# Gated delta attention in a decoder on eight cores: blocks copied and scores turned in another order, and another order in the first and last passes

### Which function is being tuned?

```
mixed = hidden_states @ W_qkv                       # 3 x 16 heads x 128
xc = conv_general_dilated(mixed^T, conv_w)          # 4 taps, causal, one filter per feature
q, k, v = split(silu(xc^T));  q = l2norm(q) * 128**-0.5;  k = l2norm(k)
beta = sigmoid(hidden_states @ W_b)
g = -exp(A_log) * softplus(hidden_states @ W_a + dt_bias)
def step(S, (q_t, k_t, v_t, g_t, b_t)):             # scan over the positions
    S = S * exp(g_t)
    delta = (v_t - k_t @ S) * b_t
    S = S + outer(k_t, delta)
    return S, q_t @ S
o = o * silu(hidden_states @ W_z);  o = o * rsqrt(mean(o*o) + eps) * norm_weight
return o @ W_out
```

### What was edited?

On ScalarE the copy of the new blocks, and with it the second values' tap and the second turn of the keys, go ahead of the silu of the first values. On TensorE the product that turns the scores goes behind the queries and the gates, and queries and gates move to the passes with odd `a` and odd `n`. In the first three passes the gram of a pair is made in the next pass, behind the first half of that pass's keys (on VectorE its sums and scaling too), and ScalarE and VectorE begin both halves of pass 0 before the decay sums; the own decay sums go to pass 1. In the last four passes, which have no keys, the values' products are spread, one of their four contraction steps at each of eight places. No operation is added or dropped.

```diff
-            act_keys, act_values = (Steps(sem(f"act_{n}"), [f"{m}_{s}" for s in range(S) for m in ("tap", "silu")]) for n in ("keys", "values"))
+            act_keys, act_values = Steps(sem("act_keys"), ["tap_0", "silu_0", "tap_1", "silu_1"]), Steps(sem("act_values"), ["tap_0", "tap_1", "silu_0", "silu_1"])
...
                 def own_queries(h):
 
-                    pe.wait_ge(*dve_keys.now(2 * h, "tap3_0"))
-                    pe.wait_ge(*dve_values.now(2 * h - SOLVED, "tap3_0"))
+                    pe.wait_ge(*dve_keys.now(2 * h + 1, "tap3_0"))
+                    pe.wait_ge(*dve_values.now(2 * h + 1 - SOLVED, "tap3_0"))
...
@@ TensorE, a pass @@
-                    k_products(0, 0, 1)
+                    def products(*which):
+                        for name, s, *steps in which:
+                            if name == "k" and has(a):
+                                project_k(a, s, steps)
+                            if name == "v" and has(n):
+                                project_v(n, s, steps)
+
+                    tail = it >= PAIRS
+                    products(("v", 0, 0) if tail else ("k", 0, 0, 1))
                     if has(r):
                         turn_v(r, 0)
-                    k_products(0, 2, 3)
+                    products(("v", 0, 1) if tail else ("k", 0, 2, 3))
                     if it == 0:
                         turn_gates()
-                    if it % 2 == 1 and has(a):
-                        norms(a // 2)
+                    if has(a - 1) and a - 1 < SOLVED:
+                        gram(a - 1)
+                    if it % 2 == 0 and has(a - 1):
+                        norms(a // 2 - 1)
                     if has(r):
                         grow(r, 0)
-                    k_products(1, 0, 1)
+                    products(("v", 0, 2) if tail else ("k", 1, 0, 1))
...
-                    if has(a):
+                    if has(a) and a >= SOLVED:
                         gram(a)
-                    v_products(1, 0, 1)
+                    products(("v", 1, 2) if tail else ("v", 1, 0, 1))
                     if has(n):
                         blocks_left(n)
                     if has(r):
                         recall(r, 3)
-                    v_products(1, 2, 3)
+                    products(("v", 1, 3) if tail else ("v", 1, 2, 3))
                     if has(n):
                         blocks_new(n)
                         turn_k(n, 1)
                     if has(r):
                         grow(r, 3)
+                    if has(a) and a % 2 == 1:
+                        own_queries(a // 2)
+                    if has(n) and n % 2 == 1:
+                        own_gates(n // 2)
                     if has(n):
                         own_turned(n)
-                    if has(a) and a % 2 == 0:
-                        own_queries(a // 2)
-                    if has(n) and n % 2 == 0:
-                        own_gates(n // 2)
-                    if has(n):
                         products_forward(n)
                         products_backward(n)
-                    if it == 0:
+                    if it == 1:
                         own_decay_sums()
@@ ScalarE, a pass @@
                     if has(n):
-                        silu_v(n, 0)
                         tap_v(n, 1)
                         blocks_new(n)
                         turned_k(n, 1)
+                        silu_v(n, 0)
                         silu_v(n, 1)
-                    if has(a) and a % 2 == 0:
+                    if has(a) and a % 2 == 1:
                         tap_q(a // 2)
@@ VectorE, a pass @@
+                    if has(a - 1) and a - 1 < SOLVED:
+                        gram_sums(a - 1)
+                        scaled_gram(a - 1)
                     if 0 < a < PAIRS:
                         taps_k(a, 0)
...
-                    if has(a):
+                    if has(a) and a >= SOLVED:
                         gram_sums(a)
                         scaled_gram(a)
```

More of the change, by code:

```diff
@@ L1394, in bank_free @@
                     if s == 0:
-                        pe.wait_ge(*dve_query.now(min((it - 1) // 2, H - 1), "tap3"))
-                        pe.wait_ge(*act_gate.now((it - 1 - SOLVED) // 2, "z"))
+                        pe.wait_ge(*dve_query.now(min(it // 2, H) - 1, "tap3"))
+                        pe.wait_ge(*act_gate.now((it - 1 - SOLVED - 1) // 2, "z"))
                 def project_k(i, s, steps):
@@ L1455, in norms @@
                     pe.wait_ge(*act_pre.now(0, "decays"))
-                    pe.wait_ge(*act_product.now(2 * h - SOLVED, "backward"))
+                    pe.wait_ge(*act_product.now(2 * h + 1 - SOLVED, "backward"))
                     for t in range(OWN_TILES):
@@ L1482, in own_scores @@
                     pe.wait_ge(*act_product.now(i - 1, "backward"))
-                    pe.wait_ge(*dve_query.now(min((i + SOLVED - 1) // 2, H - 1), "norms"))
+                    pe.wait_ge(*dve_query.now(min((i + SOLVED) // 2, H) - 1, "norms"))
                     for s in range(S):
@@ L1565, in own_gates @@
                 def own_gates(h):
-                    pe.wait_ge(*dve_values.now(2 * h, "tap3_0"))
+                    pe.wait_ge(*dve_values.now(2 * h + 1, "tap3_0"))
                     for t in range(OWN_TILES):
@@ L1577, in _ @@
                     a, n, r = it, it - SOLVED, it - SOLVED - 1
-                    def k_products(s, *steps):
-                        if has(a):
-                            project_k(a, s, steps)
-                    def v_products(s, *steps):
-                        if has(n):
-                            project_v(n, s, steps)
-                    k_products(0, 0, 1)
+                    def products(*which):
[6 more added lines that the diff above has]
+                    products(("v", 0, 0) if tail else ("k", 0, 0, 1))
                     if has(r):
                         turn_v(r, 0)
-                    k_products(0, 2, 3)
+                    products(("v", 0, 1) if tail else ("k", 0, 2, 3))
                     if it == 0:
                         turn_gates()
-                    if it % 2 == 1 and has(a):
-                        norms(a // 2)
+                    if has(a - 1) and a - 1 < SOLVED:
+                        gram(a - 1)
+                    if it % 2 == 0 and has(a - 1):
+                        norms(a // 2 - 1)
                     if has(r):
                         grow(r, 0)
-                    k_products(1, 0, 1)
+                    products(("v", 0, 2) if tail else ("k", 1, 0, 1))
                     if has(r):
@@ L1600, in _ @@
                         recall(r, 1)
-                    k_products(1, 2, 3)
+                    products(("v", 0, 3) if tail else ("k", 1, 2, 3))
                     if it == 0:
@@ L1607, in _ @@
                         own_scores(n)
-                    v_products(0, 0, 1)
+                    products(("v", 1, 0) if tail else ("v", 0, 0, 1))
                     if has(r):
                         recall(r, 2)
-                    v_products(0, 2, 3)
+                    products(("v", 1, 1) if tail else ("v", 0, 2, 3))
                     if has(n):
@@ L1794, in _ @@
                 tap_k(0, 0)
+                silu_k(0, 0)
+                tap_k(0, 1)
                 decay_sums()
@@ L1797, in _ @@
                     a, n, r = it, it - SOLVED, it - SOLVED - 1
-                    if it == 1:
+                    if it == 2:
                         own_decay_sums()
@@ L1803, in _ @@
                         turned_v(r, 0)
-                    if has(a):
-                        if a:
-                            tap_k(a, 0)
+                    if 0 < a < PAIRS:
+                        tap_k(a, 0)
                     if has(r):
@@ L1809, in _ @@
                         out(r, 6)
-                    if has(a):
+                    if 0 < a < PAIRS:
                         silu_k(a, 0)
                         tap_k(a, 1)
+                    if has(a):
                         silu_k(a, 1)
@@ L2082, in _ @@
                 taps_k(0, 0)
+                taps_k(0, 1)
                 decay_sums()
@@ L2088, in _ @@
                         reaches(r, LAST)
+                    if has(a - 1) and a - 1 < SOLVED:
+                        gram_sums(a - 1)
+                        scaled_gram(a - 1)
                     if 0 < a < PAIRS:
                         taps_k(a, 0)
-                    if it % 2 == 1 and has(a):
-                        query_norms(a // 2)
+                    if it % 2 == 0 and has(a - 1):
+                        query_norms(a // 2 - 1)
                     if has(r):
```

### What did one profiled run look like?

One profiled execution on the slowest core, in us unless ns is written; L12 is line 12 of the kernel. 1 busy time (PEld: TensorE's weight loads), 2 busy tenths in 40 slices (PEclk: granted clock), 3 DMA queues, 4 the chain that ended last, 5 costly groups with the idle time before them and its releaser, 6 DMA issues. The chain is left out here.

```text
span 2159.7 us, 40201 instructions; the slowest of 8 cores (2141.1 to 2159.7 us)
## 1 busy us (share of the span) xinstructions
PE 1803.9 (84%) x12352; PEld 1021.7 (47%) x12352; DVE 1113.6 (52%) x2419; ACT 803.3 (37%) x1663; POOL 614.1 (28%) x1325
## 2 busy tenths in 40 slices
PE   8999969888567675779999999999999999886874
PEld 3444424433233333345555555555555555554552
DVE  0554366667556653335555655545555555433136
ACT  1111126755556663223343333333333443333111
POOL 1101101111044431353345433444334454320000
PEclk9999989998888987889999999989999999976987
DMA  7000024001000001112112112121121211103700
GB/s 221 20 20 0 0 74 151 30 30 30 24 1 1 1 1 53 27 33 46 24 42 45 38 33 45 23 44 40 31 45 23 44 43 22 32 11 121 235 0 10
DMA packets 142943, 92.78 MB, mean 43 GB/s; under 512 B 110224, under 2 KB 119568, under 8 KB 141456
## 3 DMA queue, kind: packets, MB, share of 16 engines
q1 hardware_dynamic: 141008, 80.50, 14.5%
q10 hardware_dynamic: 1728, 9.71, 1.5%
HBM read 80.75 MB, written 8.91 MB: 42 GB/s over the span
## 5 line engine op out<-in xcount | busy, mean ns | idle before, releaser
L1420 PE MATMUL bank<-da_x_t,da_value_weights 128*128 128x512 f32 x512 | 260.1, 632 | 0.0
L1405 PE MATMUL bank<-da_x_t,da_key_weights 128*128 128x512 f32 x512 | 253.2, 621 | 3.1 <-DVE da_conv_q L2037 3.1
L1889 POOL TENSOR_TENSOR da_outer_product<-da_blocks_inv,da_blocks_in 128x126 f32<-128x126 f32 (+22 forms) x496 | 173.9, 351 | 180.5 <-DMA da_blocks_in<-da_grams 111.7
L1893 POOL TENSOR_TENSOR da_blocks_inv<-da_blocks_inv,da_outer_product 128x126 f32<-128x126 f32 (+22 forms) x496 | 183.5, 370 | 75.1 <-POOL da_outer_product L1889 6.0
L1970 DVE SCALAR_TENSOR_TENSOR da_conv<-bank,da_taps,da_conv 128x511 f32<-128x511 f32 (+2 forms) x192 | 143.4, 747 | 60.8 <-ACT da_conv L1706 47.1
L1963 DVE SCALAR_TENSOR_TENSOR da_conv<-bank,da_taps,da_conv 128x511 f32<-128x511 f32 (+2 forms) x192 | 143.3, 746 | 36.7 <-ACT da_conv L1693 23.4
L1405 PEld LDWEIGHTS bank<-da_x_t,da_key_weights 128*128 128x128 f32 x512 | 89.4, 193 | 82.1 <-issue 78.1
L1862 POOL TENSOR_TENSOR da_roots<-da_eps_sums,columns 128x8 f32<-128x8 f32 x32 | 52.5, 1640 | 260.9 <-DVE da_eps_sums L1992 260.9
L1420 PEld LDWEIGHTS bank<-da_x_t,da_value_weights 128*128 128x128 f32 x512 | 88.8, 193 | 72.7 <-issue 63.9
L2056 DVE SCALAR_TENSOR_TENSOR da_state<-da_state,da_decay_end,bank 128x128 f32<-128x128 f32 x192 | 57.8, 342 | 114.1 <-PE bank L1530 114.1
L542 ACT ACTIVATE xa_probs<-bank,xa_neg_max 128x512 f32<-128x512 f32 x128 | 87.1, 685 | 77.9 <-DVE xa_neg_max L626 74.8
(11 more groups left out here) (351 smaller groups left out, 3544.4 us busy)
## 6 DMA issues: line engine op xcount, KB each, us to landing
da_key_weights<-qkvz_dram SPq DMA_DIRECT2D x16, 512.0 KB, 4.3
da_value_weights<-qkvz_dram SPq DMA_DIRECT2D x16, 512.0 KB, 4.0
da_blocks_in<-da_grams SPq DMA_DIRECT2D x32, 256.0 KB, 3.9
raw<-gate_t_dram ACTq DMA_DIRECT2D x4, 1408.0 KB, 15.5
x_tok<-x_dram SPq DMA_DIRECT2D x1, 4096.0 KB, 27.5
xa_ctx_tok<-ctx_dram SPq DMA_DIRECT2D x16, 256.0 KB, 2.9
xa_ctx_t<-ctx_tiles_dram SPq DMA_DIRECT2D x16, 256.0 KB, 2.7
da_grams<-x_tok SPq DMA_DIRECT2D x128, 32.0 KB, 1.7
```

Of the source, the lines that this page charges most:

```text
L1405: mm = pe.matmul(project_bank[s][:, :], key_weights[h % 2][:, K, c, :], x_t[:, c, b, :], start=c == 0, stop=c == KT - 1)
L1420: mm = pe.matmul(project_bank[s][:, :], value_weights[h % 2][:, V, c, :], x_t[:, c, b, :], start=c == 0, stop=c == KT - 1)
L1889: pool.tensor_tensor(product, blocks_inv[:, below, j:j + 1].to_broadcast(shape), blocks_in[:, j:j + 1, 0:j].to_broadcast(shape), ALU.mult) \
L1893: pool.tensor_tensor(blocks_inv[:, below, 0:j], blocks_inv[:, below, 0:j], product, ALU.subtract) \
```

### What were the times without the change?

| | |
|---|---|
| median of 3 runs | 2163.67 us (2158.33 to 2187.44) |
| profiled execution | 2161.23 us, slowest core's span 2159.7 us |
| TensorE (PE) busy | 1803.9 us, 84% of the span |
| VectorE (DVE) busy | 1113.6 us, 52% |
| ScalarE (ACT) busy | 803.3 us, 37% |
| GpSimd (POOL) busy | 614.1 us, 28% |
| mean granted TensorE clock, core 3 | 0.907 |
| key and value products, lines 1405 and 1420 | 253.2 and 260.1 us of TensorE |

### What was predicted before the run?

TensorE was taken to bound the steady passes. Waits of 71.7 - 12 = 60 us, 50 us of clock and some 10 us for the first three and last four passes, 120 us off 2163.7, gave 2045 us, range 2018 to 2088.

### Faster or slower?

Change in run time: -5.4%.

The changed kernel took 2052.49 us in its profiled execution, and 2053.19 and 2052.74 us in two more; the kernel before took 2161.23 us when profiled. The ratio of after to before is 0.946, 95% interval 0.935 to 0.957. In many executions of either kernel one die of the chip ran at a lower clock and took longer; they are left out of the ratio and of all that follows.

What follows compares the result with a forecast made beforehand.

Steps and rivals of the forecast that it cites:

- The wait is removed: Steady passes: TensorE's wait at the turned scores for ScalarE's copy of the new blocks goes, 71.7 us in 31 passes.
- 12 us of new waits: Backward products on TensorE wait for the scores' weights from VectorE: 0.4 us on each of 32 passes.
- The clock comes back: TensorE's granted clock, mean 0.93 to 0.95, loses some 60 us of 975 us; 50 of the 60 us return.
- Which order did it: Copy starts about when the new blocks' product ends, 1437.3; queries or gates fill what latency is left; no separate sizes.
- The ends: First three passes (grams no longer hold TensorE) and last four (products spread between scan steps): some 10 us, an estimate.
- The other side: VectorE's queue makes equally long new waits, clock stays low, kernel near 2150 us; chance of within 2% was 0.04.

### Why was the prediction right?

It said 2045 us with 2018 to 2088 around it; the kernel took 2052.5. The main cause of the gain is that TensorE, which sets the pace of the steady passes, no longer idles 2.4 us near the end of each: with the two new orders in place and only a gap of 2.57 us a pass put back, the 27 full passes took 886.4 us, against 805.4 with the change and 890.0 before it, and the kernel 2144.2 us.

- **The wait is removed.** The prediction took the 71.7 us that TensorE waited for ScalarE's copy of the new blocks, behind a silu that itself waited for VectorE, and put 12 us of new waits against it, 0.4 us a pass, for the weights of the scores. The first part held to the full: no such wait is left. The second was undersized: the wait for the weights was 18.1 us in 29 passes, 0.62 us each, and a shorter one of the gates for VectorE's taps, 4.0 us in 12 passes, had not been counted. Net, in the 27 full passes, waits fell from 63.5 to 20.2 us. The forecast of 0.4 us set the end of the weights against TensorE's coming at full clock. Counted from the new blocks' product, TensorE came to the backward products 0.4 us sooner than forecast (5.2 us behind that product's start instead of 5.6), and they began 0.2 us sooner.

- **The clock comes back.** It was read from slices where the granted clock fell to 0.50 after a gap, and 50 us were put on it. Measured: 1.00 in both steady stretches instead of 0.93 to 0.95, and 41.3 us in 27 passes beyond the waits. The forecast took a loss of 6% over 975 us, of which its two stretches cover 650. The Trainium skill (TensorE: Matmul & The Clock Gate, "What's actually happening") says that the clock gate follows how busy the engine has been and has two levels, half and full; this trace agrees, with the queries at 3.94 us before and 2.04 us after. The gap put back cost 81.0 us in the 27 passes for 49.7 us of net waiting, at a clock of 0.95 to 0.96.

- **Which order did it.** The prediction named the copy ahead of the silu as what lets the block chain end early, and the queries and gates as filling what latency is left. The first is shown: with ScalarE's order alone put back the kernel took 2135.5 us. TensorE then hardly waits for the copy (0.2 us at most), but VectorE idles 1.46 us before its second taps, and a gap of 1.84 us a pass opens at the backward products, which need the weights. So the early second tap on ScalarE, moved along with the copy, is a part of what the order gives. The second is not: with the turned scores put back ahead of the queries it took 2054.1 us, the same as the full change. The copy ends before TensorE gets there either way, so there was nothing left to fill.

- **The ends.** Ten us were put on the first three and last four passes, as an estimate. With the order of these passes alone put back the kernel took 2062.8 us, so they are worth some 10 us. In the first passes most of the wait that was removed came back as others: the grams no longer hold TensorE for the keys' silus (18.8 us of waits), but the first solved inverse comes only 4.8 us earlier, and TensorE waits 22.6 us for it instead of 14.6. That the sum came out near the ten is in part luck, as the ten were not worked out.

- **The other side** was that VectorE's queue, query taps included, would make new gaps as long as the old. It did not: the only new one that recurs in every pass is 0.6 us, and the clock stayed at 1.00. The key products' wait for the query taps was 1.2 us once from 940 to 1846 us.

The step that missed is the size of the new waits: 12 us were forecast, and they are 18.1 + 4.0 = 22 us. The other terms came near. Taken from 27 to 32 passes, an estimate from the figures above, the waits gave 51 us instead of 60 and the clock 49 instead of 50; with the 10 us of the ends that is 110 us, against 111 measured (2163.7 to 2052.5) and 120 forecast.

### What carries over to other kernels?

Look at what stands in front of the producer in its own engine's queue, not only at the producer: here a copy of 0.76 us waited behind a silu that waited for a third engine, and the move of three steps ahead of it in that queue was worth some 80 us with the rest of the change in place (2135.5 against 2052.5). Where the granted clock is below 1.00 in a stretch bounded by TensorE, price a gap above its length (1.6 times here) and look for the slices in which the clock falls right behind it. When two changes close the same gap, the one at the source may leave the other nothing: test each alone.

### What did the runs show of the hardware that was not expected?

Gaps of the same length did not all cost clock. With a gap of 2.57 us put back into each pass, the clock fell to half at all 14 gaps of the 27 full passes that end with the queries, and at 3 of the 13 that end with the gates; these runs don't show why. Most full passes took 31.9 or 32.9 us in turn. Before the change they came as 31.5, 33.1 and 34.2 us, with gaps of 2.3 to 2.8 us. So a gap's price in clock is a mean over many passes and can't be read from one. With gaps of about 0.6 us the clock was 1.00 through all 27 full passes. Gaps of 1.84 us, with ScalarE's order put back, were enough to bring it to 0.95 and 0.96.
